# Edge-gated graph layer: thirteen blocks of neighbour rows fetched row by row from two other queues

## The chip, the cores and the metric

The kernel runs on one core of one Trainium2 chip. The metric is device time in microseconds (us). Lower is better.

## The reference

The inputs are 12,500 nodes `x` of 64 floats, 412,500 edges (`src`, `dst`, sorted by `dst`) with 32 attributes each, and the weights. In short:

```
h    = relu(layernorm(x))                    # 12500 x 64
h0   = edge_attr @ W0 + b0                   # 412500 x 64
t    = gelu(gelu(h0) @ W1 + b1) @ W2 + b2
s    = (h0 + t) @ W3 + b3                    # a score of 64 for each edge
msg  = h[src] * s
wV   = segment_sum(msg, dst) / max(count(dst), 1)
out  = x + wV @ Wo + bo
```

The gather `h[src]` reads one row of 256 bytes for each of the 412,500 edges, at an address that only the input knows.

## The kernel before

**Stages.** A prologue computes `h` for all nodes (VectorE and ScalarE) and writes it to the tensor `h_rows` in device memory (`h_dram` in the code). Beside it VectorE finds the least and greatest destination of each block. Then the edges go by in 403 blocks of 1024, that is 8 tiles of 128 edges (`NB`, `BLOCK`, `TILES`; the last block has 7 tiles). Near block 391 the nodes that are already complete are projected and written (`project_early`, `output_early`), and after the last block the rest.

**A block.** TensorE computes `h0` from the attributes (`first`, L480, 4 matmuls), the second layer (`second`, L488, 2), the score with its bias, its share of the attributes and of the second gelu (`last`, L494, L499, L503: 2, 4 and 8), and the sums over edges with one-hot destinations (`sums`, L514 and L521: 8 and 2). It does them staggered: in step b, `second(b)`, `first(b + 2)`, `sums(b - 3)`, `last(b - 1)`. ScalarE does two gelus of 128x512 for each block (L407 for `g1`, L413 for `g2`), in the order `g2(b)`, `g1(b + 2)`. VectorE multiplies the score by the gathered rows (`message`, L735, waiting at L734 for the score and for the rows), builds the one-hots (L726) and adds a window of 64 sums to `acc` (L852 to L863), for which it loads one register (L868). TensorE's loop is unrolled by 8 blocks. VectorE's is unrolled whole, in a branch that is taken when the destinations of every block lie within 64 nodes, as here; the other branch (`wide`) is not run.

**The gathers.** GpSimd issues one indirect DMA for each tile (`gather`, L349): 128 rows of 256 bytes of `h_rows`, at the 128 indices of the tile, into one of 16 slots of `rows` (`G_RING`). Ahead of block b + 16 it waits until the message of block b is done (its slot is free) and until the score of block b + 8 is done (`LAG`; the two waits of `gather_ahead`, L369 and L370). It so runs at most 8 blocks ahead of the scores. Indices of the first 32 blocks are loaded as they are, those of the others turned round by TensorE (`turn`). The first 6 blocks take `x` and normalise it in place.

**The other queues.** SyncE issues the loads. In the main loop that is two DMAs (L280) for each two blocks of attributes, into a ring of 8 blocks (`IN_RING`): after the score of block b + 1 it loads blocks b + 7 and b + 8. ScalarE issues DMAs only in the prologue (the stores of `h_rows`, L397).

**Memory.** `ln_sq` holds 2 x 25 x 64 floats for each partition for the layer norm. In the main loop, the first 8 of 25 rows of each half are the two one-hot buffers (`hot`). `acc` has 65 partitions, one for each feature and one for the count.

Of the kernel before, what the change touches and what calls it, by code (L numbers as in the profile page):

```python
# [30 lines left out]
D = 64  # L31
# [17 lines left out]
EPS = 1e-5  # L49

G_RING = 16
IDX_GROUP = 8
IDX_GROUPS = 4
IDX_FIRST = IDX_GROUP * IDX_GROUPS
# [26 lines left out]
def edge_gated_layer(nc, x, edges, src, dst, dst_rows, weights, out):  # L81

    with ExitStack() as ctx:
# [6 lines left out]
        def sem(name):  # L90
# [20 lines left out]
        acc = sb("acc", [DC, N + WIN])  # L111
# [10 lines left out]
        top = sb("top", [1, NB], I32)  # L122
        span = sb("span", [1, NB], I32)
# [5 lines left out]
        diag_i = sb("diag_i", [P, P], I32)  # L129
# [4 lines left out]
        rows = sb("rows", [P, G_RING, TILES, D])  # L134

        rows_i = rows[:, G_RING // 2:G_RING, :, :].rearrange("p (c k) t d -> p c (k t d)", c=CHUNKS
                                                             ).bitcast(I32)
        hot = ln_sq[:, :, 0:TILES, :]
        hot_b = hot[:, :, :, :].rearrange("p k t n -> p k (t n)").bitcast(BF16)
        msg = sb("msg", [P, 2, TILES, D])  # L140
        cnt_new = sb("cnt_new", [DC, 2, WIN])
        ones_b = sb("ones_b", [P, 1], BF16)
        fill = sb("fill", [P, 2])
# [48 lines left out]
        attr_in = [sem(f"attr_in{h}") for h in range(IN_RING // 2)]  # L192
        idx_in = [sem(f"idx_in{q}") for q in range(IDX_GROUPS)]
        gathered = [sem(f"gathered{s}") for s in range(G_RING)]
        h0_done = sem("h0_done")
        g1_done = sem("g1_done")
        h1_done = sem("h1_done")
# [44 lines left out]
        def uses(b, ring):  # L242

            return (b >> ring.bit_length() - 1) + 1

        def tiles_of(b):
            return LAST_TILES if isinstance(b, int) and b == NB - 1 else TILES
# [11 lines left out]
        @block.sync  # L259
        def _(sp):  # L260
            def load_idx(q):

                at = q * IDX_GROUP
                sp.dma_start(idx[:, at:at + IDX_GROUP, :],
                             src[at:at + IDX_GROUP, :, :].rearrange("b p t -> p b t")
                             ).then_inc(idx_in[q], 16)

            def load_src(c):

                first, n = chunk(c)  # L270
# [24 lines left out]
            sp.dma_start(wp[:, :], weights).then_inc(weights_in, 16)  # L295
            load_attr(0)
            load_idx(1)
            sp.dma_start(dst_i[:, :, :], dst).then_inc(dst_in, 16)
            for b in range(2, IN_RING, 2):
                load_attr(b)  # L300
            for q in range(2, IDX_GROUPS):
                load_idx(q)
            sp.dma_start(x_late[:, :, :], x[N_EARLY:N, :].rearrange("(t p) d -> p t d", p=NP)
                         ).then_inc(x_late_in, 16)

            sp.wait_ge(bounds_step, 1 + 2 * CHUNKS)
# [5 lines left out]
            sp.dma_start(top[:, :], bounds_dram[1:2, 0:NB]).then_inc(base_in, 16)  # L312

            sp.wait_ge(raw_ready, len(jobs) - LN_STEPS)
            for c in range(TURN_CHUNKS):
                load_src(c)

            for b in range(1, NB - IN_RING + 1, 2):
                sp.wait_ge(score_done, b + 1)
                load_attr(b + IN_RING - 1)  # L320

            for half in range(2):
                k0, k1 = half * len(groups) // 2, (half + 1) * len(groups) // 2
                c0, c1 = groups[k0][0], sum(groups[k1 - 1])
# [10 lines left out]
        def _(pool):  # L335
            pool.iota(iota_i[:, :], pattern=[[1, WIN]], base=0, channel_multiplier=0
                      ).then_inc(set_up, 1)
            pool.iota(diag_i[:, :], pattern=[[1, P]], base=0, channel_multiplier=-1
                      ).then_inc(diag_set, 1)

            def gather(b, s, table):
                slot = s % G_RING
                if s < IDX_FIRST and s % IDX_GROUP == 0:
                    pool.wait_ge(idx_in[s // IDX_GROUP], 16)
                if s >= IDX_FIRST and (s - IDX_FIRST) % P == 0:
                    pool.wait_ge(idx_ready, ((s - IDX_FIRST) // P + 1) * (TILES // TURN_TILES))

                for t in range(tiles_of(b)):
                    pool.indirect_dma_start(  # L349
                        rows[:, slot, t, :], None, table,  # L350
                        bass.IndirectOffsetOnAxis(ap=idx[:, s, t:t + 1], axis=0),
                    ).then_inc(gathered[slot], 16)
# [20 lines left out]
            for b in range(NB - G_RING):  # L373
                gather_ahead(b, b)


        @block.scalar
        def _(act):
# [71 lines left out]
            gelu_first(2, 2)  # L450
            gelu_first(3, 3)
            act.wait_ge(w_last_ready, 7)
            for b in range(2, NB):
# [203 lines left out]
        def _(dve):  # L657
# [20 lines left out]
            dve.tensor_scalar(diag[:, :], diag_i[:, :], 0.0, None, ALU.is_equal).then_inc(diag_ready, 1)  # L678

            def source(k):  # L680
                if k < LN_STEPS:
# [48 lines left out]
            def message(b, s):  # L730

                dve.wait_ge(score_done, b + 1)
                n = tiles_of(b)
                dve.wait_ge(gathered[s % G_RING], (uses(b, G_RING) - 1) * 16 * TILES + 16 * n)  # L734
                dve.tensor_tensor(msg[:, s % 2, 0:n, :],  # L735
                                  ps_s[s % 2][:, 0:n * D].rearrange("p (t d) -> p t d", d=D),
                                  rows[:, s % G_RING, 0:n, :], ALU.mult).then_inc(msg_done, 1)

            def rel_of(b):
                return dst_rel[:, one(b), :].rearrange("p o t -> p (o t)")  # L740
# [34 lines left out]

            dve.wait_ge(base_in, 32)
            chained(dve.tensor_tensor(span[:, :], top[:, :], base_b[0:1, :], ALU.subtract))
            chained(dve.tensor_reduce(widest[:, :], span[:, :], AX_X, ALU.max))  # L780
# [162 lines left out]
            with dve.Else():  # L943
# [9 lines left out]
                blocks_loop(dve, 2 + TURNS, NB, G_RING, wide)  # L953
                dve.sem_inc(acc_done, 1)
                output_early()

# [58 lines left out]
```

## Time and profile before

| | us |
|---|---|
| median of 3 runs | 4794.61 |
| lowest, highest | 4791.05, 4795.59 |
| the profiled execution | 4792.99 |
| its span, first to last instruction | 4791.2 |

The profile is of one execution. Its engines are TensorE (PE, with the weight loads apart as PEld), VectorE (DVE), ScalarE (ACT), GpSimd (POOL) and SyncE (SP). "Busy" leaves out waits, registers and the issuing of DMAs by SP and ACT, which stand as SPq and ACTq. The indirect DMAs of GpSimd do count as busy. TensorE's clock has two levels, 1.2 and 2.4 GHz; the granted clock is given as a share of 2.4. The page shows the same picture over the whole span: no stage but the first 3% stands out.

### The profile page before, as it was taken

The page shows a single profiled execution, that of the slowest core. Times are in us where ns is not written, and L with a number is a line of the kernel's source. Part 1 is how long each engine was busy: PE and PEld are TensorE (multiplying, and loading weights), DVE is VectorE, ACT ScalarE, POOL GpSimd, SP SyncE. Part 2 cuts the span into 40 slices and gives each one's busy share as a digit, 9 for nine tenths or more (in the row PEclk, how much of TensorE's full clock was granted, in tenths as well). Part 3 has the DMA queues.
Part 4 walks back from the last instruction along what each step waited for, and adds up shares of the span by engine and source line. Part 5 has one row for each costly group of instructions (what it writes and reads, how often), then busy time and mean ns, then how long its engine had stood idle before and what let it go on. Part 6 is the DMA issues. An engine that isn't in the chain of part 4 may idle for free.

```text
span 4791.2 us, 34896 instructions
## 1 busy us (share of the span) xinstructions
PE 3250.4 (68%) x12356; PEld 2122.2 (44%) x12357; DVE 1079.6 (23%) x2573; ACT 567.8 (12%) x838; POOL 3042.0 (63%) x3229
## 2 busy tenths in 40 slices
PE   2666666676666666766666666666677666666768
PEld 1444444444444444444444444444444444444446
DVE  5222222222222221222212222222222222222224
ACT  3111111111111111111111111111111111111100
POOL 6666666666666666666666666666666666666661
PEclk8877777777777777777777777777777777777777
DMA  5111111111111111111111111111111111111111
GB/s 133 34 34 33 34 36 34 34 33 34 34 34 33 36 34 34 33 36 34 34 34 33 34 34 33 34 33 36 34 34 34 35 34 33 32 35 34 34 34 36
DMA packets 169539, 174.68 MB, mean 36 GB/s; under 512 B 63905, under 2 KB 115618, under 8 KB 169088
## 3 DMA queue, kind: packets, MB, share of 16 engines
q0 software_dynamic: 103136, 105.82, 12.4%
q1 hardware_dynamic: 65704, 64.90, 4.8%
q10 hardware_dynamic: 616, 3.20, 0.2%
q14 instruction: 73, 0.60, 0.0%
q8 instruction: 10, 0.16, 0.0%
HBM read 167.28 MB, written 6.40 MB: 36 GB/s over the span
## 4 chain that ended last, share of the span: by engine, by line
PE 67%; issue 31%; DVE 1%; another core or an unknown queue 1%; DMA 0%; ACT 0%; SPq 0%; DVEq 0%
PE ps_sa L503 6%; PE ps_wb L514 6%; PE ps_wa L514 6%; PE ps_sb L503 6%; PE ps_sa L499 6%; PE ps_sb L499 5%; PE ps_sa L494 5%; PE ps_sb L494 5%; PE ps_h0a L480 5%; PE ps_h1b L488 5%; PE ps_h1a L488 5%; PE ps_h0b L480 5%; PE ps_wa L521 2%; PE ps_wb L521 2%
## 5 line engine op out<-in xcount | busy, mean ns | idle before, releaser
L349 POOL DMA_INDIRECT rows<-h_rows,idx x3175 | 2996.0, 944 | 1682.0 <-issue 927.6
L514 PE MATMUL ps_wa<-ln_sq,msg 128*128 128x128 f32 x1616 | 297.2, 303 | 337.1 <-issue 336.1
L514 PE MATMUL ps_wb<-ln_sq,msg 128*128 128x128 f32 x1608 | 297.1, 307 | 333.6 <-issue 330.3
L514 PEld LDWEIGHTS ps_wb<-ln_sq,msg 128*128 128x128 f32 x1608 | 266.5, 218 | 398.8 <-issue 387.8
L514 PEld LDWEIGHTS ps_wa<-ln_sq,msg 128*128 128x128 f32 x1616 | 265.9, 215 | 383.3 <-issue 371.9
L480 PE MATMUL ps_h0a<-attr,w_in 128*128 128x256 f32 x808 | 270.0, 439 | 181.7 <-issue 165.7
L503 PE MATMUL ps_sa<-w_gelu,g 128*128 128x128 f32 x1616 | 302.8, 326 | 122.3 <-issue 119.0
L503 PE MATMUL ps_sb<-w_gelu,g 128*128 128x128 f32 x1608 | 296.6, 323 | 127.5 <-issue 126.8
L413 ACT ACTIVATE g<-ps_h1b,wp 128x512 f32<-128x512 f32 x201 | 138.1, 687 | 1897.3 <-remote 1381.6
L503 PEld LDWEIGHTS ps_sa<-w_gelu,g 128*128 128x128 f32 x1616 | 277.9, 235 | 168.8 <-issue 153.7
L503 PEld LDWEIGHTS ps_sb<-w_gelu,g 128*128 128x128 f32 x1608 | 275.2, 234 | 171.8 <-issue 157.9
L852 DVE TENSOR_REDUCE cnt_new<-ps_wb 1x64 f32<-1x256 f32 x201 | 84.8, 422 | 1118.3 <-remote 639.0
L413 ACT ACTIVATE g<-ps_h1a,wp 128x512 f32<-128x512 f32 x202 | 138.8, 687 | 1663.1 <-remote 1155.2
L480 PEld LDWEIGHTS ps_h0a<-attr,w_in 128*128 128x128 f32 x808 | 181.2, 225 | 340.1 <-issue 309.6
L852 DVE TENSOR_REDUCE cnt_new<-ps_wa 1x64 f32<-1x256 f32 x202 | 85.3, 422 | 1082.1 <-remote 851.3
L499 PE MATMUL ps_sa<-w_attr,attr 128*128 128x256 f32 x808 | 280.4, 467 | 60.6 <-issue 59.9
L480 PE MATMUL ps_h0b<-attr,w_in 128*128 128x256 f32 x804 | 258.3, 437 | 88.3 <-issue 75.5
L488 PE MATMUL ps_h1b<-g,wp 128*128 128x512 f32 x402 | 267.7, 750 | 64.0 <-ACT g L407 47.3
L735 DVE TENSOR_TENSOR msg<-ps_sb,rows 128x512 f32<-128x512 f32 x201 | 138.5, 689 | 719.7 <-remote 453.2
L735 DVE TENSOR_TENSOR msg<-ps_sa,rows 128x512 f32<-128x512 f32 x202 | 139.1, 689 | 690.9 <-remote 564.1
L499 PE MATMUL ps_sb<-w_attr,attr 128*128 128x256 f32 x804 | 272.5, 459 | 31.8 <-issue 31.2
L494 PE MATMUL ps_sa<-b_last,wp 1*128 1x512 f32 x404 | 265.7, 734 | 39.8 <-issue 39.6
(103 smaller groups left out, 2664.5 us busy)
## 6 DMA issues: line engine op xcount, KB each, us to landing
attr<-in_edges SPq DMA_DIRECT2D x402, 128.0 KB
rows<-h_rows,idx POOLq DMA_INDIRECT x3175
xs<-in_x SPq DMA_DIRECT2D x4, 700.0 KB
h_rows<-ln_d ACTq DMA_DIRECT2D x4, 700.0 KB
dst_i<-in_dst SPq DMA_DIRECT2D x1, 1612.0 KB
rows<-in_dst_rows SPq DMA_DIRECT2D x4, 384.0 KB
out<-ln_d SPq DMA_DIRECT2D x1, 1530.0 KB
out<-ln_d SPq DMA_DIRECT2D x1, 1470.0 KB
```

Of the source, the lines that this page charges most:

```text
L349: pool.indirect_dma_start(rows[:, slot, t, :], None, table, bass.IndirectOffsetOnAxis(ap=idx[:, s, t:t + 1], axis=0),).then_inc(gathered[s ...
L413: act.activation(g2[:, s % 2, :], ps_h1[s % 2][:, :], ACT.Gelu, bias=wp[:, C_B1:C_B1 + 1]).then_inc(g2_done, 1)
L480: mm = pe.matmul(ps_h0[s % 2][:, j * 2 * P:(j + 1) * 2 * P], w_in[:, j, :], attr[:, s % IN_RING, :, :].rearrange("p k e -> p (k e)"), star ...
L488: pe.matmul(ps_h1[s % 2][:, :], w1, g1[:, s % 2, :], start=True, stop=True).then_inc(h1_done, 1)
L494: pe.matmul(ps_s[s % 2][:, :], one_row.to_broadcast([1, P]), b_last[0:1, :, :].rearrange("p t d -> p (t d)"), start=True, stop=False, skip ...
L499: pe.matmul(four, attr[:, s % IN_RING, k, :], w_attr[:, :].rearrange("p (j c) -> p j c", j=2), start=False, stop=False, skip_group_check=True)
L503: mm = pe.matmul(ps_s[s % 2][:, j * 2 * D:(j + 1) * 2 * D], g2[:, s % 2, j * P:(j + 1) * P], w_gelu[:, :], start=False, stop=(j == TILES / ...
L514: pe.matmul(window[0:m * D, 0:m * WIN], msg[:, s % 2, t:t + m, :].rearrange("p t d -> p (t d)"), hot[:, k, t:t + m, :].rearrange("p t n -> ...
L521: last = pe.matmul(window[D:DC, CNT:CNT + m], ones_b[:, :], hot_b[:, k, 2 * at + 1:2 * (at + m):2], start=(q == 0), stop=(q == 1), skip_gr ...
L735: dve.tensor_tensor(msg[:, s % 2, 0:n, :], ps_s[s % 2][:, 0:n * D].rearrange("p (t d) -> p t d", d=D), rows[:, s % G_RING, 0:n, :], ALU.mu ...
L852: return dve.tensor_reduce(cnt_new[D:DC, k, :], counts.rearrange("o (t n) -> o n t", n=WIN), AX_X, ALU.add)
```

## The change

Every 31st block (29, 60, ..., 401: 13 blocks) is a spare (`is_spare`). GpSimd no longer gathers it, and the ring of 16 slots is shared by the other 390 blocks (`place` numbers them). A spare's 1024 rows are fetched by single DMAs of 256 bytes from one row of `h_rows` to one partition, with the source address from a register. They go to two buffers, in rows 8 to 15 of each half of `ln_sq`, free in the main loop.

The indices of a spare lie on 32 partitions, 32 words each (`spare_idx`, in partitions 96 to 127 of the tensor that holds `acc`). SyncE loads them in the prologue with 13 DMAs, and VectorE multiplies them once by 256 to make byte addresses. A part is 32 rows: one load of 32 registers from one partition, then 32 DMAs. Of the 32 parts of a spare SyncE does the first 19, ScalarE the other 13. SyncE does whole parts ahead of each pair's attribute loads, up to a budget of 20 rows for each block. ScalarE issues 7 rows after each of its two gelus. From the third spare on both wait first for the message of the spare two before, whose buffer it takes. The message of a spare waits for all 1024 rows on a semaphore of its own.

`top`, `span` and `diag_i` move into free parts of other tensors. In the branch that isn't run, a loop is unrolled.

```diff
+PERIOD = 31
+SPARE_AT = PERIOD - 2
+SPARE_BUFS = 2
+LOADED = 32
+SP_PARTS = 19
+SP_ROWS = 20
+ACT_ROWS = 7
...
+        spare = ln_sq[:, :, TILES:2 * TILES, :]
+        spare_idx = acc_all[3 * PARTS:4 * PARTS, 0:SPARES * LOADED]...
...
+            for k in range(SPARES):
+                sp.dma_start(spare_idx[:, k, :],
+                             src[k * PERIOD + SPARE_AT, :, :].rearrange("(q r) t -> q (r t)", r=Q)
+                             ).then_inc(spare_idx_in, 16)
...
+            def spare_part(k, q):
+                if q == 0 and k >= SPARE_BUFS:
+                    sp.wait_ge(msg_done, (k - SPARE_BUFS) * PERIOD + SPARE_AT + 1)
+                _, at = nc.values_load_multi_w_load_instructions(
+                    spare_idx[q:q + 1, k, :], engines=(mybir.EngineType.SP,), ...)
+                for r in range(LOADED):
+                    p, t = q * Q + r // TILES, r % TILES
+                    sp.dma_start(spare_bytes[p:p + 1, k % SPARE_BUFS, t, :],
+                                 h_bytes[bass.ds(at[r], ROW_BYTES)].unsqueeze(0)).then_inc(spare_in[k], 16)
...
+            def spare_rows(b):
+                while parts_done[0] < len(parts) and (parts_done[0] + 1) * LOADED <= (b + 2) * SP_ROWS:
+                    spare_part(*parts[parts_done[0]])
+                    parts_done[0] += 1
-            for b in range(1, NB - IN_RING + 1, 2):
-                sp.wait_ge(score_done, b + 1)
-                load_attr(b + IN_RING - 1)
+            for b in range(1, NB, 2):
+                spare_rows(b)
+                if b + IN_RING - 1 < NB:
+                    sp.wait_ge(score_done, b + 1)
+                    load_attr(b + IN_RING - 1)
...
-            def gather_ahead(b, s):
-                pool.wait_ge(msg_done, b + 1)
-                pool.wait_ge(score_done, b + (G_RING - LAG + 1))
-                gather(b + G_RING, s + G_RING, h_dram)
+            ringed = [b for b in range(NB) if not is_spare(b)]
+            def gather_ahead(n):
+                pool.wait_ge(msg_done, ringed[n - G_RING] + 1)
+                pool.wait_ge(score_done, ringed[n - LAG] + 1)
+                gather(ringed[n], ringed[n], h_dram)
...
             for b in range(2, NB):
                 gelu_second(b, b)
+                spare_rows((b - 2) * 2 * ACT_ROWS)
                 if b + 2 < NB:
                     gelu_first(b + 2, b + 2)
+                spare_rows((b - 2) * 2 * ACT_ROWS + ACT_ROWS)
...
+                if is_spare(s):
+                    dve.wait_ge(spare_in[k], 16 * BLOCK)
+                    near = spare[:, k % SPARE_BUFS, :, :]
...
+            dve.tensor_scalar(spare_idx[:, :, :], spare_idx[:, :, :], ROW_BYTES, None, ALU.mult
+                              ).then_inc(spare_at_ready, 1)
```

## Rows read from the trace of the kernel before

**Rows 1.** The page: busy time by engine, and DMA queue 0 (packets, MB, share).
```profile
PE 3250.4 (68%) x12356; PEld 2122.2 (44%) x12357; DVE 1079.6 (23%) x2573; ACT 567.8 (12%) x838; POOL 3042.0 (63%) x3229
...
q0 software_dynamic: 103136, 105.82, 12.4%
```

**Rows 2.** The page: the chain that ended last, by engine.
```profile
PE 67%; issue 31%; DVE 1%; another core or an unknown queue 1%; DMA 0%; ACT 0%; SPq 0%; DVEq 0%
```

**Rows 3.** GpSimd's gathers by line, and its waits: us in total, times, longest.
```profile
L349 POOL DMA_INDIRECT rows<-h_rows,idx x3175 | 2996.0, 944 | 1682.0 <-issue 927.6 <-remote 375.7 <-DVE msg L735 361.7
...
POOL rows L349 <- remote: 375.7, 85, 5.5
POOL rows L349 <- DVE msg L735: 361.7, 85, 46.2
```

**Rows 4.** Timeline, GpSimd, 1942 to 2036 us: start, us, what [idle before].
```profile
1942.20 0.94 POOL L349 DMA_INDIRECT rows<-h_rows,idx  x1 [3.54 <-DVE msg L735]
...
1949.69 0.94 POOL L349 DMA_INDIRECT rows<-h_rows,idx  x1 [0.30 <-issue]
...
1970.92 0.94 POOL L349 DMA_INDIRECT rows<-h_rows,idx  x1 [0.30 <-issue]
1976.78 0.94 POOL L349 DMA_INDIRECT rows<-h_rows,idx  x1 [4.92 <-DVE msg L735]
...
2011.83 0.94 POOL L349 DMA_INDIRECT rows<-h_rows,idx  x1 [5.40 <-remote]
...
2035.12 0.94 POOL L349 DMA_INDIRECT rows<-h_rows,idx  x1 [3.61 <-DVE msg L735]
```

**Rows 5.** Timeline, TensorE, 1949 to 1978 us, some of its matmuls.
```profile
1949.79 1.02 PE L488 MATMUL ps_h1a<-g,wp 128*128 128x512 f32 x2
...
1955.72 1.02 PE L488 MATMUL ps_h1b<-g,wp 128*128 128x512 f32 x2
...
1961.20 0.27 PE L514 MATMUL ps_wa<-ln_sq,msg 128*128 128x128 f32 x1 [1.72 <-issue]
...
1975.93 1.87 PE L499 MATMUL ps_sa<-w_attr,attr 128*128 128x256 f32 x4 [2.49 <-issue]
```

**Rows 6.** Windows: stretch, us, busy (x instructions) by engine, clock, DMA share, GB/s.
```profile
1957.40:1972.00 14.60, 4.11 (x12) 2.17 (x12) 0.86 (x4) 0.69 (x1) 11.11 (x12) 0.68 0.14 27
1979.30:1991.00 11.70, 11.70 (x58) 7.98 (x58) 2.46 (x6) 1.38 (x2) 8.96 (x10) 0.98 0.14 27
4680.00:4710.00 30.00, 29.21 (x133) 29.21 (x133) 16.87 (x43) 0.00 (x0) 0.00 (x0) 0.50 0.00 1
110.00:4740.00 4630.00, 3183.51 (x12095) 2081.20 (x12094) 991.60 (x2434) 524.74 (x788) 2972.40 (x3150) 0.75 0.16 34
```

**Rows 7.** Four lines: duration in ns, least/median/most; first and last start.
```profile
L312 SPq DMA_DIRECT2D top<-block_bounds x1: 294/294/294, 53.4 to 53.4; - x1
...
L280 SPq DMA_DIRECT2D attr<-in_edges x404: 497/605/1537, 8.6 to 4744.7; - x135
...
L271 SPq DMA_DIRECT2D ln_d<-in_src x3: 336/339/440, 101.1 to 102.0; - x3
...
L868 DVEq TENSOR_LOAD <-base_b x403: 298/303/1608, 111.3 to 4781.9; - x135
```

**Rows 8.** ScalarE's gelus by line, one of four alike.
```profile
L413 ACT ACTIVATE g<-ps_h1b,wp x201: 687/687/689, 103.7 to 4766.5; 128x512 f32<-128x512 f32 x101
```

**Rows 9.** Timeline of SyncE's DMA issues, 40 to 52 us and near 2018.
```profile
40.93 4.79 SPq L303 DMA_DIRECT2D x_late<-in_x  x1
50.65 0.38 SPq L307 DMA_DIRECT2D block_bounds<-bounds  x1
...
2017.87 1.25 SPq L280 DMA_DIRECT2D attr<-in_edges  x2
```

**Rows 10.** VectorE's subtraction of the block bounds, one line.
```profile
L779 DVE TENSOR_TENSOR span<-top,base_b x1: 558/558/558, 101.0 to 101.0; 1x403 int32<-1x403 int32 x1
```

More of the change, by code:

```diff
@@ L51 @@
 G_RING = 16
+PERIOD = 31
+SPARE_AT = PERIOD - 2
+SPARES = len(range(SPARE_AT, NB, PERIOD))
+SPARE_BUFS = 2
+LOADED = 32
+PARTS = BLOCK // LOADED
+Q = LOADED // TILES
+SP_PARTS = 19
+SP_ROWS = 20
+ACT_ROWS = 7
+ROW_BYTES = 4 * D
 IDX_GROUP = 8
@@ L110, in edge_gated_layer @@
         y_late = sb("y_late", [NP, LATE_TILES, D])
-        acc = sb("acc", [DC, N + WIN])
+        acc_all = sb("acc", [P, N + WIN])
+        acc = acc_all[0:DC, :]
         ln_d = sb("ln_d", [P, 4, LN_ROWS, D])
@@ L121, in edge_gated_layer @@
         base_b = sb("base_b", [P, NB], I32)
-        top = sb("top", [1, NB], I32)
-        span = sb("span", [1, NB], I32)
+        top = ln_sq[0:1, 0, 2 * TILES:LN_ROWS, :].rearrange("p t d -> p (t d)")[:, 0:NB].bitcast(I32)
+        span = ln_sq[0:1, 1, 2 * TILES:LN_ROWS, :].rearrange("p t d -> p (t d)")[:, 0:NB].bitcast(I32)
         late = sb("late", [1, 1], I32)
@@ L194, in edge_gated_layer @@
         gathered = [sem(f"gathered{s}") for s in range(G_RING)]
+        spare_idx_in = sem("spare_idx_in")
+        spare_at_ready = sem("spare_at_ready")
+        spare_in = [sem(f"spare_in{k}") for k in range(SPARES)]
         h0_done = sem("h0_done")
@@ L244, in uses, with is_spare, place @@
             return (b >> ring.bit_length() - 1) + 1
+        def is_spare(s):
+            return s % PERIOD == SPARE_AT
+        def place(b):
+            return b - (b + PERIOD - 1 - SPARE_AT) // PERIOD
+        h_bytes = h_dram.rearrange("n d -> (n d)").bitcast(mybir.dt.uint8)
+        spare_bytes = spare[:, :, :, :].bitcast(mybir.dt.uint8)
         def tiles_of(b):
@@ L311, in _ @@
                          ).then_inc(base_in, 16)
-            sp.dma_start(top[:, :], bounds_dram[1:2, 0:NB]).then_inc(base_in, 16)
+            sp.dma_start(top, bounds_dram[1:2, 0:NB]).then_inc(base_in, 16)
             sp.wait_ge(raw_ready, len(jobs) - LN_STEPS)
@@ L316, in _ @@
                 load_src(c)
-            for b in range(1, NB - IN_RING + 1, 2):
-                sp.wait_ge(score_done, b + 1)
-                load_attr(b + IN_RING - 1)
+            sp.wait_ge(spare_at_ready, 1)
+            sp.wait_ge(h_out, 32 * LN_STEPS)
+            def spare_part(k, q):
+                if q == 0 and k >= SPARE_BUFS:
+                    sp.wait_ge(msg_done, (k - SPARE_BUFS) * PERIOD + SPARE_AT + 1)
+                _, at = nc.values_load_multi_w_load_instructions(
+                    spare_idx[q:q + 1, k, :], engines=(mybir.EngineType.SP,),
+                    min_val=0, max_val=(N - 1) * ROW_BYTES,
+                    skip_runtime_bounds_check_because="a source is a node, and the DMA checks its bounds")
+                for r in range(LOADED):
+                    p, t = q * Q + r // TILES, r % TILES
+                    sp.dma_start(spare_bytes[p:p + 1, k % SPARE_BUFS, t, :],
+                                 h_bytes[bass.ds(at[r], ROW_BYTES)].unsqueeze(0)).then_inc(spare_in[k], 16)
+            parts = [(k, q) for k in range(SPARES) for q in range(SP_PARTS)]
+            parts_done = [0]
+            def spare_rows(b):
[7 more added lines that the diff above has]
+                    load_attr(b + IN_RING - 1)
             for half in range(2):
@@ L365, in _ @@
                 gather(b, b, h_dram)
-            def gather_ahead(b, s):
-                pool.wait_ge(msg_done, b + 1)
-                pool.wait_ge(score_done, b + (G_RING - LAG + 1))
-                gather(b + G_RING, s + G_RING, h_dram)
-            for b in range(NB - G_RING):
-                gather_ahead(b, b)
+            ringed = [b for b in range(NB) if not is_spare(b)]
[3 more added lines that the diff above has]
+                gather(ringed[n], ringed[n], h_dram)
+            for n in range(G_RING, len(ringed)):
+                gather_ahead(n)
         @block.scalar
@@ L452, in _, with spare_rows @@
             act.wait_ge(w_last_ready, 7)
+            act.wait_ge(spare_at_ready, 1)
+            act.wait_ge(h_out, 32 * LN_STEPS)
+            rows_ahead = [(k, q, r) for k in range(SPARES) for q in range(SP_PARTS, PARTS) for r in range(LOADED)]
+            at = []
+            def spare_rows(first_row):
+                for k, q, r in rows_ahead[first_row:first_row + ACT_ROWS]:
+                    if r == 0:
+                        if q == SP_PARTS and k >= SPARE_BUFS:
+                            act.wait_ge(msg_done, (k - SPARE_BUFS) * PERIOD + SPARE_AT + 1)
+                        _, at[:] = nc.values_load_multi_w_load_instructions(
+                            spare_idx[q:q + 1, k, :], engines=(mybir.EngineType.Activation,),
+                            min_val=0, max_val=(N - 1) * ROW_BYTES,
+                            skip_runtime_bounds_check_because="a source is a node, and the DMA checks its bounds")
+                    p, t = q * Q + r // TILES, r % TILES
+                    act.dma_start(spare_bytes[p:p + 1, k % SPARE_BUFS, t, :],
+                                  h_bytes[bass.ds(at[r], ROW_BYTES)].unsqueeze(0)).then_inc(spare_in[k], 16)
             for b in range(2, NB):
                 gelu_second(b, b)
+                spare_rows((b - 2) * 2 * ACT_ROWS)
                 if b + 2 < NB:
                     gelu_first(b + 2, b + 2)
+                spare_rows((b - 2) * 2 * ACT_ROWS + ACT_ROWS)
         @block.tensor
@@ L733, in message @@
                 n = tiles_of(b)
-                dve.wait_ge(gathered[s % G_RING], (uses(b, G_RING) - 1) * 16 * TILES + 16 * n)
+                if is_spare(s):
+                    k = s // PERIOD
+                    dve.wait_ge(spare_in[k], 16 * BLOCK)
+                    near = spare[:, k % SPARE_BUFS, :, :]
+                else:
+                    slot = place(s) % G_RING
+                    dve.wait_ge(gathered[slot], (uses(place(b), G_RING) - 1) * 16 * TILES + 16 * n)
+                    near = rows[:, slot, 0:n, :]
                 dve.tensor_tensor(msg[:, s % 2, 0:n, :],
                                   ps_s[s % 2][:, 0:n * D].rearrange("p (t d) -> p t d", d=D),
-                                  rows[:, s % G_RING, 0:n, :], ALU.mult).then_inc(msg_done, 1)
+                                  near, ALU.mult).then_inc(msg_done, 1)
             def rel_of(b):
@@ L952, in _ @@
                     wide(2 + k, 2 + k)
-                blocks_loop(dve, 2 + TURNS, NB, G_RING, wide)
+                for b in range(2 + TURNS, NB):
+                    wide(b, b)
                 dve.sem_inc(acc_done, 1)
```

16 lines of the change are left out of this document (10 added, 6 removed).

## The prediction

> **What bounds the kernel now.** I read the page first. TensorE is busy 68% of the span and GpSimd 63%, and no other engine over 23% [rows 1]. The chain that ended last is TensorE for 67% and "issue" for 31%: it never leaves TensorE for a gather [rows 2]. That alone would say that fewer gathers buy nothing. The waits and the timeline say more.
>
> The 3175 gathers from `h_rows` take 944 ns each and follow one another with 0.30 us between; 1942.20 to 1949.69 holds six, so 1.248 us each and 9.98 us for the 8 of a block [rows 3, 4]. 403 blocks at that pace are 4022 us; the span is 4791. The difference is mostly GpSimd's own waits: 375.7 us in 85 and 361.7 us in 85, 737 us in all; one of 46.2 us is the projection, and the other 169 are 4.1 us each [rows 3]. They stand at the start of a block, where the gather waits for a score 8 blocks back: at 1942.20 (3.54 us), 1976.78 (4.92), 2011.83 (5.40), 2035.12 (3.61) [rows 4]. Between the starts behind them lie 34.58, 35.05 and 23.29 us, less the pause 29.7, 29.7 and 19.7: three, three and two blocks of gathers.
>
> What TensorE does between them is the point. Some matmuls follow closely: its matmul L488 starts at 1949.79 and, for the next block, at 1955.72, so a block takes 5.93 us, half of GpSimd's 9.98. Then, from about 1957.4, it crawls with no wait: single matmuls, as at 1961.20 with 1.72 us of "issue" before it, and at 1975.93 it goes on in fours [rows 5]. The windows put it in numbers: 58 matmuls in 11.7 us at clock 0.98; 12 in 14.6 us while GpSimd issues 12 gathers; and 133 in 30 us, though at the 1.2 GHz level (0.50), when GpSimd has nothing to issue [rows 6]. TensorE recovers 4 us after the last gather ahead of a pause (it ends at 1971.86, the fours begin at 1975.93 [rows 4, 5]), and falls back about 15 us after gathers resume (1942.20 to 1957.4; 1976.78 to past 1991.0). So the two engines work in a cycle of 2 or 3 blocks: gathers without a break, a crawl, GpSimd runs 8 blocks ahead and stops, TensorE makes up 2 to 3 blocks. The cycle is as long as its gathers plus a pause: 2 x 9.98 + 3.5 = 23.5, 3 x 9.98 + 5 = 34.9 us. In that sense the gathers set the pace, though every pause is a wait for TensorE. Why TensorE crawls beside gathers no row says; I use only that it does.
>
> **The change, part by part.**
> *13 of the 403 blocks leave GpSimd*: 104 gathers, 104 x 1.248 = 129.8 us of issue. Each falls in one cycle, whose gathers shrink by 9.98 us. That takes away crawl, not fast time: in the crawl TensorE does 12 matmuls in 14.6 us [rows 6] where a block has 30 (12,095 in 4630 us over 403 blocks, nearly), so 9.98 us of it were worth 8.2 matmuls, 0.27 block, and must be made up at 5.93 us a block: 1.6 us. Net 8.4 us for each, 13 x 8.4 = 109 us. Bounds: 11.8 us each (4630 us for the 3150 gathers of 394 blocks [rows 6], if a whole block vanished) is 153; nothing is the other bound (the pause grows by what the gathers shrink).
>
> *The ring of 16 holds the other 390 blocks*; the waits stay one ring and 8 gathered blocks back. Cost 0; beside a skipped block GpSimd may run 9 ahead, which gains at most one pause. Semaphores count the same.
>
> *SyncE issues 19 of 32 parts of each*: 247 parts, 7904 row DMAs, and 247 loads of 32 registers. No row shows a DMA from a register's address. The nearest is SyncE's `top`, one partition of 1.6 KB: 294 ns [rows 7], and 43 ns to the next (two attribute DMAs of 605 take 1.25 us [rows 9]), so 0.337 us. The dearest ordinary issue is the attribute load, 605 ns [rows 7]: 0.65 us with its gap. I take 0.337, since a row of 256 bytes is like `top`. A load of one register on VectorE takes 303 ns [rows 7]. 32 at once lie between that and 32 x 0.303 = 9.7 us. I take 3 us: one instruction, but something for each word. A part then costs 32 x 0.337 + 3 = 13.8 us, and SyncE 247 x 13.8 + 402 attribute DMAs x 0.648 = 3409 + 260 = 3669 us. It has from 102 us (after its three index loads [rows 7]) to some 50 us before the end, about 4530, so it is 81% full. That hides it: attribute loads are issued 7 blocks ahead and needed 3 to 5 blocks later, over 18 us even in a fast stretch, against at most two parts, 27.6 us, ahead of one; in a mean block of 11.5 us (4521 over 394), 5 blocks are 57. Cost 0, and the point where cover ends is a part of (4530 - 260) / 247 = 17.3 us.
>
> The Trainium skill ("Runtime: NRT & Kernel Launch", Instruction fetch mechanics) puts register loads from HBM at about 200 ns a register even in bulk. No run here shows it, and these loads are from SBUF; by it a part would be 10.8 + 6.4 = 17.2 us and SyncE just full, with the time still near my forecast.
>
> *ScalarE issues 13 parts of each*: 169 x 13.8 = 2332 us beside 806 gelus x 0.687 = 554 us [rows 8], 63% of 4580. Per block 14 rows and 14/32 of a load, 6.0 us, with the gelus 7.4 us. That is over the fast block's 5.93, so it falls behind by 1.5 us a block for 2 or 3 blocks. TensorE uses the second gelu one block later and the first two blocks later; that lead of over 5.9 us hides 3 to 4.5 us. Cost 0 to 3 us per cycle (169 cycles, 0 to 507 us if that lead weren't there); I take 0. Queued behind ScalarE's rows are only its gelus, and its own wait is for the message two spares earlier, 31 blocks old by then.
>
> *The message of a spare waits for 1024 rows.* SyncE's budget completes block 29's rows at its step 29, one part after score 28, 13.8 us, about one mean block; ScalarE's 416th row falls at its step 31, just ahead of the sums of block 29. For blocks 29, 60 and 91 this may be late by a few us; later budgets run ahead by 0.6 block per spare on SyncE. VectorE stands at that wait with its additions and one-hots behind it, and TensorE's sums behind them. I take 2 us for each of the three, 6 us in all, of which GpSimd's lead hides nothing; 0 to 20.
>
> *The prologue.* 13 index loads on SyncE (13 x 0.35 = 4.6 us) lie between 45.72, where the load of `x_late` has been issued, and 50.65, where it waits for bounds [rows 9]. If they run over, the block bounds come later, which VectorE uses at 101.0 only [rows 10]. VectorE's multiplication of 416 words is like its subtraction of 403, 0.56 us [rows 10], on the path: 0.6 us. `span`, `top` and the table of differences move at no cost, and the unrolled other branch does not run. The tail: block 401 is a spare, so 7 of the last 15 gathers remain behind the projection, inside the 13 above.
>
> **The sum**, against the profiled execution's 4793.0 us (span 4791.2 and 1.8 around it): 4793 - 109 + 6 + 1 = 4691. The median of the runs shown is 1.6 us above, so 4692 us.
>
> **The rivals.**
> *SyncE becomes the bound (slower).* If 32 rows and a load cost over 17.3 us, SyncE can't keep up, attribute loads and spares come late and all else waits. The time is 102 + 260 + 50 + 247 parts: at 18 us 4858, at 19 us 5105; with loads at 9.7 us (20.5 a part) 5476; with rows at 0.65 us and a load at 0.3 (21.1) 5624. For it: neither price has a row, and the margin is 3.5 us on 13.8. Against: the two nearest rows, together 11.1 us.
>
> *The pause grows by what the gathers shrink (no change).* TensorE is the bound, the chain is right, and a skipped block makes GpSimd wait 10 us longer: 4793 + 7 = 4800 at most. For it: the chain, and that the 170 pauses wait for TensorE. Against: TensorE's 12 matmuls in 14.6 us end with the gathers, not with a wait of its own. This is also how the change would fail to do what it says.
>
> *Rows do to TensorE what gathers do (slower).* 34 row DMAs per block from two other queues go on in GpSimd's pauses. If TensorE's recovery waits for them too, each of 169 pauses grows: by 2.5 us, some two thirds of what TensorE needs now after the last gather, that is 422 us, and the time is 4691 + 422 = 5113. It decides if recovery comes 0.6 us later on average (109 / 169). Against: attribute loads of 256 KB lie in fast stretches (2017.87) without a mark [rows 9]. For: the gathers' own 103,136 packets fill 12.4% of 16 engines, 92 ns a packet [rows 1].
> The Trainium skill ("DMA: Bandwidth & Descriptors", Why a DMA increments its semaphore by 16 and not by 1) says that a DMA over one partition runs on one engine, the lowest-numbered. No run before the change shows it. By that rule 13,312 rows and their completions, 26,624 x 92 ns = 2450 us, would fall on one engine: half of its time, and the last share of each gather later, which leans to this rival.
>
> **How the numbers follow.** Forecast 0.61, SyncE the bound 0.20, no change 0.10, rows like gathers 0.09. The forecast's own range is 4635 (153 saved, nothing late, the pause shorter) to 4765. For 8 in 10 I leave out the upper half of the slower cases: 4635 to 4980. A measurement of this kernel tells 0.2% (10 us) from no change. Faster by more: 0.61. Within: 0.08 of the third case. Slower: 0.20 + 0.09 + 0.02 = 0.31.
>
> **What would show it.** GpSimd with 3119 gathers at 944 ns; around each spare a cycle about 8 us shorter; some 160 to 170 pauses of about 4 us, not longer. SyncE's row DMA at 0.3 to 0.4 us and a load at 1 to 6 us; the last row of SyncE before 4640. VectorE's wait at a spare's message within a few us. ScalarE's gelus no later than TensorE needs them. The prediction is wrong if a part of SyncE takes over 17.3 us, if TensorE's fast block gets longer than 5.93 us, or if TensorE's recovery moves well past 4 us after the last gather.

## The result, and the profile after

| kernel | median us | lowest to highest | runs |
|---|---|---|---|
| before | 4794.30 | 4790.12 to 4799.24 | 10 |
| after | 5712.93 | 5692.44 to 5758.70 | 10 |

The ratio is 1.193, with a 95% interval of 1.190 to 1.196: 919 us slower, where 102 us faster was forecast. The time also lies outside the range of 4635 to 4980. The profiled execution of the kernel after spans 5705.9 us.

The page of the kernel after: busy time by engine, and the chain that ended last by engine and line.

```profile
PE 2996.1 (53%) x12356; PEld 2038.1 (36%) x12357; DVE 1085.1 (19%) x2573; ACT 584.5 (10%) x838; POOL 2943.3 (52%) x3125
...
SPq 61%; issue 36%; PE 2%; DVE 0%; DMA 0%; another core or an unknown queue 0%; DVEq 0%
```

Before, this chain was 67% TensorE [rows 2]. Now it is SyncE's queue, and TensorE is 2% of it. Next the page's row of the gathers, and the waits of all engines, the two longest and GpSimd's and VectorE's: us in total, times, longest.

```profile
L413 POOL DMA_INDIRECT rows<-h_rows,idx x3071 | 2897.3, 943 | 2693.6 <-DVE msg L829 1635.5
```

```profile
PEld ps_h0a L567 <- DMA attr<-in_edges: 2577.5, 166, 37.8
PE ps_h0a L567 <- DMA attr<-in_edges: 2438.6, 160, 37.0
POOL rows L413 <- DVE msg L829: 1635.5, 254, 49.5
```

104 gathers from `h_rows` went, as foreseen (3175 to 3071 [rows 3]), and one still takes 943 ns. But TensorE now waits 2439 us for attribute loads, in 160 waits. Before, it had no such wait worth a row. ("remote", further down, is a releaser that the profile can't name.) GpSimd's waits for messages follow from that: 361.7 us in 85 [rows 3] became 1635.5 us in 254.

SyncE itself waits for almost nothing. These are its longest waits: us in total, times, longest.

```profile
SPq L390 <- DVE y_late L937: 37.5, 1, 37.5
SPq L310 <- PE ps_sb L590: 27.8, 1, 27.8
SPq L360 <- DVE msg L829: 3.7, 3, 1.7
```

L310 is the attribute load. It waits for a score once in 198 times: to all the other steps SyncE comes late. What fills its queue is seen from its lines: duration in ns, least/median/most, first and last start. L366 is a row (the register's address costs an instruction of its own, MOVE, ahead of the DMA), L360 SyncE's load of 32 registers, L530 ScalarE's.

```profile
L366 SPq MOVE ln_sq<-h_rows x7904: 1/29/1471, 104.6 to 5662.7; - x198
L366 SPq DMA_DIRECT2D ln_sq<-h_rows x7904: 1/225/1598, 104.8 to 5662.8; - x198
...
L360 SPq TENSOR_LOAD <-acc x247: 16/2300/2425, 102.7 to 5646.2; - x124
...
L530 ACTq TENSOR_LOAD <-acc x169: 3/2302/2466, 108.2 to 5471.9; - x169
```

By the medians a part is 32 x 0.32 + 2.3 = 12.6 us, less than the 13.8 that I forecast. But from the start of each load to the start of what follows its 32 rows the 247 parts take 12.0 us at the least, 20.2 in the median and 21.5 in the mean, 5309 us together. With 102.7 us ahead of the first, 252.6 us of attribute issues and 41.6 us of other things that is 5706 us, the whole span. So a row is sometimes at its price and sometimes far above. The timelines show when. First SyncE's, 1985 to 2060 us, then GpSimd's starts after a pause in the same stretch (those 0.30 us behind the one before left out, but for the last one ahead of the next pause): start, us, what, count, [idle before].

```profile
1995.72 28.13 SPq L366 DMA_DIRECT2D ln_sq<-h_rows  x32
2023.90 1.27 SPq L310 DMA_DIRECT2D attr<-in_edges  x2
2027.66 19.88 SPq L366 DMA_DIRECT2D ln_sq<-h_rows  x32
2047.59 1.28 SPq L310 DMA_DIRECT2D attr<-in_edges  x2
```

```profile
1985.57 0.94 POOL L413 DMA_INDIRECT rows<-h_rows,idx  x1 [7.92 <-DVE msg L829]
...
1998.03 0.94 POOL L413 DMA_INDIRECT rows<-h_rows,idx  x1 [2.78 <-DVE msg L829]
...
2016.75 0.94 POOL L413 DMA_INDIRECT rows<-h_rows,idx  x1 [0.30 <-issue]
2021.95 0.94 POOL L413 DMA_INDIRECT rows<-h_rows,idx  x1 [4.26 <-remote]
```

32 rows take 28.13 us in one part and 19.88 in the next. Cut to two stretches, SyncE's timeline shows both speeds in one part, the first beside gathers that have run on since 1998.03, the second behind the last of them (2016.75 to 2017.69).

```profile
2007.40 9.21 SPq L366 DMA_DIRECT2D ln_sq<-h_rows  x5
2020.17 3.68 SPq L366 DMA_DIRECT2D ln_sq<-h_rows  x10
```

5 rows in 9.21 us, then 10 rows in 3.68. The first DMA of the 10 is still slow (0.70 us); the others follow from 2020.87, 3.2 us after the end of the last gather. Instruction by instruction, the MOVE of the first stretch at 2008.113 is followed by its DMA at 2008.814 and that one by the next MOVE at 2010.292: steps of 0.70 us or about twice that. ScalarE's rows do the same at the same times:

```profile
2008.93 6.29 ACTq L535 DMA_DIRECT2D ln_sq<-h_rows  x7
...
2022.24 1.86 ACTq L535 DMA_DIRECT2D ln_sq<-h_rows  x6
```

This is the crawl of TensorE in [rows 5] (1.72 us of "issue" before one matmul) and [rows 6] (12 matmuls in 14.6 us), on two more engines. Over the whole trace, 4889 of SyncE's steps from one row's DMA to the next are under 0.4 us (1385 us together), and 2815 lie from 0.4 to 3 us (3379 us, 1.20 us each).

### The profile page after: what moved, and what is told of

The parts are those of the page before. It is cut to its first block, busy times and chain, and to the rows that moved or that the text cites. A ratio compares the mean times of both kernels' runs of the same rounds, so it can differ in the third digit from the quotient of the medians.

```text
span 5705.9 us, 61838 instructions
## 1 busy us (share of the span) xinstructions
PE 2996.1 (53%) x12356; PEld 2038.1 (36%) x12357; DVE 1085.1 (19%) x2573; ACT 584.5 (10%) x838; POOL 2943.3 (52%) x3125
## 4 chain that ended last, share of the span: by engine, by line
SPq 61%; issue 36%; PE 2%; DVE 0%; DMA 0%; another core or an unknown queue 0%; DVEq 0%
SPq L366 49%; SPq L360 8%; SPq L310 3%; PE ps_h1a L643 0%; PE ps_h1b L643 0%; SPq L328 0%; SPq L337 0%; PE ps_sb L586 0%; PE ps_sb L581 0%; PE ps_wb L601 0%; PE ps_h0a L567 0%; PE ps_wa L601 0%; PE ps_sb L590 0%; PE ps_sa L586 0%; PE ps_sa L581 0%
## 5 line engine op out<-in xcount | busy, mean ns | idle before, releaser
L413 POOL DMA_INDIRECT rows<-h_rows,idx x3071 | 2897.3, 943 | 2693.6 <-DVE msg L829 1635.5
L567 PE MATMUL ps_h0a<-attr,w_in 128*128 128x256 f32 x808 | 359.4, 590 | 2506.3 <-DMA attr<-in_edges 2438.6
L601 PEld LDWEIGHTS ps_wb<-ln_sq,msg 128*128 128x128 f32 x1608 | 336.8, 291 | 55.7 <-issue 28.0
L473 ACT ACTIVATE g<-ps_h0a,wp 128x512 f32<-128x512 f32 x202 | 138.8, 687 | 1603.7 <-PE ps_h0a L567 1101.7
L581 PE MATMUL ps_sb<-b_last,wp 1*128 1x512 f32 x402 | 283.5, 791 | 0.0
L586 PEld LDWEIGHTS ps_sb<-w_attr,attr 128*128 128x128 f32 x804 | 165.4, 228 | 221.9 <-issue 204.1
L586 PE MATMUL ps_sa<-w_attr,attr 128*128 128x256 f32 x808 | 232.2, 409 | 10.2 <-issue 10.2
L601 PE MATMUL ps_wa<-ln_sq,msg 128*128 128x128 f32 x1616 | 217.0, 278 | 31.1 <-DVE msg L829 24.8
L601 PEld LDWEIGHTS ps_wa<-ln_sq,msg 128*128 128x128 f32 x1616 | 215.2, 194 | 43.3 <-issue 32.9
L473 ACT ACTIVATE g<-ps_h0b,wp 128x512 f32<-128x512 f32 x201 | 138.1, 687 | 848.5 <-issue 782.9
```

The source lines that it names most:

```text
L413: pool.indirect_dma_start(rows[:, slot, t, :], None, table, bass.IndirectOffsetOnAxis(ap=idx[:, s, t:t + 1], axis=0),).then_inc(gathered[s ...
L473: act.activation(g1[:, s % 2, :], ps_h0[s % 2][:, :], ACT.Gelu, bias=b0).then_inc(g1_done, 1)
L567: mm = pe.matmul(ps_h0[s % 2][:, j * 2 * P:(j + 1) * 2 * P], w_in[:, j, :], attr[:, s % IN_RING, :, :].rearrange("p k e -> p (k e)"), star ...
L581: pe.matmul(ps_s[s % 2][:, :], one_row.to_broadcast([1, P]), b_last[0:1, :, :].rearrange("p t d -> p (t d)"), start=True, stop=False, skip ...
L586: pe.matmul(four, attr[:, s % IN_RING, k, :], w_attr[:, :].rearrange("p (j c) -> p j c", j=2), start=False, stop=False, skip_group_check=True)
L601: pe.matmul(window[0:m * D, 0:m * WIN], msg[:, s % 2, t:t + m, :].rearrange("p t d -> p (t d)"), hot[:, k, t:t + m, :].rearrange("p t n -> ...
```

## The experiments

The theory: while gathers go without a break, every engine's instructions slow to about 0.7 us each. So SyncE is the bound, although its instructions are cheap. The rivals: the rows' transfers crowd the gathers or the DMA engines; the loads of registers are too dear; the spares do not help in the first place.

**1. The spares alone.** Spare blocks are not gathered, no row is fetched, and the message of a spare multiplies what its buffer holds.

```diff
-            parts = [(k, q) for k in range(SPARES) for q in range(SP_PARTS)]
+            parts = []
-            rows_ahead = [(k, q, r) for k in range(SPARES) for q in range(SP_PARTS, PARTS) for r in range(LOADED)]
+            rows_ahead = []
-                    dve.wait_ge(spare_in[k], 16 * BLOCK)
```

> The changed kernel without any row DMA or register load: GpSimd skips the 13 blocks, VectorE multiplies by what lies in the spare buffers and waits for no rows. The rows of the 13 blocks are left out of the computation. Theory 1 (SyncE's issue is the bound of the changed kernel; the gathers set the pace otherwise): 8.4 us less for each spare than the kernel before, 4685 us, at most 153 less, 4640. Theory 2 (TensorE is the bound and the pause grows by what the gathers shrink): 4794 us, no change.

Measured: 4662.93 us (before in the same call 4789.14), ratio 0.9731 [0.9715, 0.9748]. The waits of GpSimd:

```profile
POOL rows L413 <- DVE msg L828: 371.8, 83, 50.6
...
POOL rows L413 <- remote: 363.2, 85, 5.5
```

126 us for 13 spares, 9.7 us each. The pauses are as many and as long as before (375.7 and 361.7 us, 85 each [rows 3]). The gain is there; the rival of the growing pause is out.

**2 and 3. One queue's rows at a time.** In the first ScalarE fetches nothing, in the second SyncE; the message waits for the rows that are fetched. The other rows are missing.

```diff
-            rows_ahead = [(k, q, r) for k in range(SPARES) for q in range(SP_PARTS, PARTS) for r in range(LOADED)]
+            rows_ahead = []
-                    dve.wait_ge(spare_in[k], 16 * BLOCK)
+                    dve.wait_ge(spare_in[k], 16 * SP_PARTS * LOADED)
```

> SyncE's 19 parts of each spare alone, ScalarE's 13 parts are not fetched (left out of the computation). Theory 1 (SyncE is the bound, each of its instructions slowed by the gathers, whatever ScalarE does): 5650 to 5720 us, as the changed kernel, with parts of about 21 us. Theory 2 (it takes the rows of both queues, 34 a block, on the same DMA engine): clearly under that, near 5250, the loss in proportion to the 19 of 32 parts.

> ScalarE's 13 parts of each spare alone, SyncE's 19 parts are not fetched (left out of the computation). Theory 1 (SyncE's full queue makes all the loss): within 50 us of the kernel that only skips, 4685 to 4740 us. Theory 2 (rows slow TensorE or the gathers through the DMA engines or ScalarE's gelus come late): 5000 to 5200 us, the loss in proportion to 13 of 32 parts.

Measured: SyncE's alone 5601.82 us, ratio 1.1687 [1.1626, 1.1747]; ScalarE's alone 4745.11 us, 0.9909 [0.9893, 0.9926]. A wait of each, SyncE's rows first:

```profile
PE ps_h0a L567 <- DMA attr<-in_edges: 1722.5, 135, 32.0
```

```profile
PE ps_h1b L575 <- ACT g L473: 141.4, 42, 11.0
```

SyncE's part alone makes nearly all of the loss, 939 us over experiment 1. ScalarE's costs 82 us, in part as late gelus. The first is 48 us under my range for theory 1, the second 5 us above it; theory 2 is far off in both.

**4. The gathers away.** GpSimd gathers the first 16 blocks only, and no message waits for a gather after them; all else is experiment 2. Beside it the kernel before with the same cut.

> As SyncE's rows alone (5602 us), but GpSimd gathers nothing after the first 16 blocks; VectorE multiplies by what lies in the slots (left out of the computation). Theory 1 (gathers slow SyncE's instructions): a part at 32 x 0.32 + 2.3 = 12.5 us, 247 parts + attribute loads + ends, near 3500 us, with no row at over 0.5 us. Theory 2 (SyncE is slow through its own rows): near 5600 us.

> The kernel before, but GpSimd gathers nothing after the first 16 blocks; VectorE multiplies by what lies in the slots (left out of the computation). Theory 1 (TensorE crawls because of the gathers): 403 blocks near 5.94 us, 2500 to 2700 us, no crawl. Theory 2 (TensorE's crawl is its own, by its use or its clock): 4000 us or more.

Measured, one run each: 3631.18 us with SyncE's rows, 2587.07 without spares. SyncE's timeline near 2000 us in the first:

```profile
2005.20 10.15 SPq L366 DMA_DIRECT2D ln_sq<-h_rows  x32
2015.40 1.25 SPq L310 DMA_DIRECT2D attr<-in_edges  x2
2019.09 23.00 SPq L366 DMA_DIRECT2D ln_sq<-h_rows  x64
```

Without gathers 32 rows take 10.15 us, and a part (counted as above) 12.4 us at the least, 12.8 in the median and 13.0 in the mean. The same 7904 rows, with the same transfers, run at the price of their medians. SyncE's queue is full here too (247 parts are 3223 us of the span of 3629), which is why 3631 is above 2587; and it is above the 3500 that I expected. The windows of the second, us, then busy (x instructions) by engine, clock, DMA share and GB/s:

```profile
1000.00:1100.00 100.00, 100.00 (x509) 69.77 (x508) 41.45 (x102) 22.99 (x34) 0.00 (x0) 1.00 0.07 21
```

The same stretch of the kernel before:

```profile
1000.00:1100.00 100.00, 66.57 (x256) 42.74 (x255) 19.48 (x48) 11.51 (x18) 65.67 (x71) 0.77 0.17 33
```

Without gathers TensorE does 509 matmuls in 100 us and never crawls: 5.9 us a block, the fast block of [rows 5]. Beside 71 gathers it does 256. From 200 us on, 1177 of TensorE's steps from one matmul to the next are within some 4% of 0.70 us or of two, three or four times that in the kernel before; none is without gathers, and 34 are with SyncE's rows but no gathers. So the crawl comes from the gathers, and SyncE's is the same crawl.

**5 to 8. What in a row costs.** All have 13 spares and leave ScalarE's rows out. 5 fetches from fixed addresses: one DMA for a row, neither MOVE nor load. 6 keeps the load of 32 registers and puts two semaphore increments in place of each row's MOVE and DMA. 7 and 8 have no load, and one or two increments for a row. From 6 to 8 the spares' rows are missing, in 5 they are other rows. The edit of 5 and of 6:

```diff
-                _, at = nc.values_load_multi_w_load_instructions(...)
-                                 h_bytes[bass.ds(at[r], ROW_BYTES)].unsqueeze(0)).then_inc(spare_in[k], 16)
+                                 h_bytes[bass.ds(((q * LOADED + r) * 20 + k) * ROW_BYTES, ROW_BYTES)].unsqueeze(0)).then_inc(spare_in[k], 16)
```

```diff
-                    sp.dma_start(spare_bytes[p:p + 1, k % SPARE_BUFS, t, :],
-                                 h_bytes[bass.ds(at[r], ROW_BYTES)].unsqueeze(0)).then_inc(spare_in[k], 16)
+                    sp.sem_inc(spare_in[k], 8)
+                    sp.sem_inc(spare_in[k], 8)
```

> As SyncE's rows alone (5602 us), but the 7904 row DMAs read from fixed addresses: no load of registers and no register move, one instruction for each row and not two. The rows are not the spare's (left out of the computation). Theory 1 (a limit on instructions, shared by all engines, while the gathers go; each instruction counts once): half the instructions, SyncE no longer the bound, 4700 to 4780 us. Theory 2 (each DMA issued beside gathers costs 1.2 us however it is addressed): 7904 x 0.6 us on average and more, SyncE stays the bound, 5100 to 5500 us.

> As SyncE's rows alone (5602 us), but each row DMA is replaced by two increments of the same semaphore on SyncE: the loads of 32 registers stay, no row is moved (left out of the computation), two instructions for each row. Theory 1 (instructions count, not DMAs): well above the kernel that only skips (4663), with SyncE at 0.7 us an instruction beside gathers, 5000 to 5600 us. Theory 2 (the DMAs cost, through the queue or the DMA engine): 4663 to 4700 us.

> As sync_fixed_rows (13 spares, 7904 rows by SyncE, no loads of addresses), with each row DMA replaced by one increment of the same semaphore: one instruction for one, and no transfer, so that the spares' messages multiply stale rows. Theory that each recorded instruction takes its share of a budget common to all engines while the gathers go on: 7904 x 6.0 to 7.5 ns is 47 to 59 us over the 4663 without rows, so 4710 to 4722, and the rest of what the fixed rows cost (some 30 of 85 us) belongs to the DMAs. If instructions count alone, and the DMA's transfer nothing, it is as the fixed rows, against the kernel before 0.984. Rival, that the transfers and their completions on the DMA engines cost: 4663 to 4675, ratio 0.973 to 0.976. The increments should come 0.7 us apart beside the gathers' last microseconds and some 17 ns apart elsewhere.

> The same with two increments for each row, 15,808 instructions on SyncE, still no transfer. Shared budget: twice the cost of one increment, 95 to 119 us over 4663, so 4758 to 4782 (ratio 0.993 to 0.998). Rival (transfers cost, instructions don't): 4663 to 4680 again. If the cost is the bursts in which SyncE holds back its own attribute loads, TensorE's waits for attributes show it and the time rises faster than in proportion.

| for each row, on SyncE | instructions | us | ratio to before | SyncE's waits for a score, us |
|---|---|---|---|---|
| nothing (experiment 1) | 0 | 4662.93 | 0.9731 [0.9715, 0.9748] | 3434 |
| one increment (7) | 7904 | 4691.07 | 0.9793 [0.9767, 0.9819] | 1277 |
| one DMA, fixed address (5) | 7904 | 4748.48 | 0.9848 [0.9829, 0.9867] | 158 |
| two increments (8) | 15,808 | 4880.85 | 1.0186 [1.0163, 1.0209] | 80 |
| two increments and loads (6) | 15,808 + 247 | 4942.13 | 1.0245 [1.0228, 1.0262] | 69 |
| MOVE, DMA and loads (2) | 15,808 + 247 | 5601.82 | 1.1687 [1.1626, 1.1747] | 29 |

(Experiments 5 and 6 ran beside a before of 4826.32 us, 7 and 8 beside 4789.49, 1 and 2 beside 4789.14; compare the ratios.)

The line of the first increment in 8, and SyncE's waits in 8 and in 7:

```profile
L362 SPq EVENT_SEMAPHORE  x7904: 1/17/1411, 102.2 to 4832.3; - x198
```

```profile
SPq L310 <- PE ps_sb L586: 66.4, 13, 42.8
...
SPq L310 <- remote: 11.3, 5, 10.6
```

```profile
SPq L310 <- remote: 893.8, 78, 25.5
SPq L310 <- PE ps_sb L585: 234.3, 44, 58.4
SPq L310 <- PE ps_sa L585: 148.6, 20, 11.6
```

An increment takes 17 ns in the median and moves no data. 15,808 of them are 0.27 ms of work, yet they fill SyncE's queue of 4.8 ms: steps of 0.6 to 1.6 us between instructions, some 4380 of them, sum to 3830 us. TensorE then waits 451.5 us for attributes, where with one increment it had no such row. So transfers are not needed for the slowdown, and the number of instructions on a queue counts, whatever they move. My own expectation failed three times here. One increment cost less than I wrote (0.62% of 4790 is 30 us, not 47 to 59). Two did not cost twice that but 218 us, because at about that number SyncE's queue is full (the last sentence of that expectation is what came: waits for attributes, and a time out of proportion). And two increments with the loads (6) took 4942 us, under the 5000 to 5600 of my theory 1. So the number alone does not decide: as many instructions, but MOVE and DMA (2), lose 0.144 of 4790 us, 690 us, more than (6). How much of that is their plain length (0.25 against 0.034 us) and how much longer stalls is not separated. The transfers as such are not it: in (5) the same number of rows of the same size is moved beside the gathers, for 0.0055 or 26 us more than one increment each (7). Nor are the loads of registers, by themselves: (6) and (8) differ by them, 0.0059 or 28 us. It is what all of it adds up to on one queue: in the table, the time runs away once SyncE has no waits left.

**9. Half the density.** A spare every 62 blocks, so six, with half the rows for each block; all rows are fetched and the result is whole.

```diff
-PERIOD = 31
+PERIOD = 62
-SP_ROWS = 20
-ACT_ROWS = 7
+SP_ROWS = 10
+ACT_ROWS = 4
```

> The full change at half the rate: every 62nd block is a spare (6 instead of 13), SyncE's budget is 10 rows a block, ScalarE's 4 after each gelu. Theory 1: SyncE needs 114 parts of about 21 us, 2400 us, and is never the bound; the time is the one before less 6 x 8.4, 4740 to 4760 us. Theory 2 (rows cost TensorE in proportion, with no threshold): half of the loss, about 5250 us.

Measured: 4811.87 us, ratio 1.0061 [1.0039, 1.0084], above my expected range. The waits of SyncE and TensorE:

```profile
SPq L310 <- remote: 226.9, 13, 32.9
SPq L310 <- PE ps_sb L590: 209.1, 20, 65.5
```

```profile
PE ps_h0a L567 <- DMA attr<-in_edges: 53.2, 13, 12.4
```

SyncE has room again (436 us of waits in these two rows), and attribute waits are down to 53 us. Yet six spares, worth 6 x 9.7 = 58 us, cost 81 us: 13.5 us for each. So the change does not pay at half its density either. Two things were not as I expected. A part took 33.6 us in the mean, not 21, so its price is no constant. And the cost is not in waits for attributes: TensorE's crawl begins 12.2 us after a pause of the gathers ends, in the median, against 14.8 in experiment 1. In experiments 3, 5 and 7, where TensorE has no row of waits for attributes, it is 12.7, 12.5 and 12.7. More instructions beside the gathers thus leave TensorE a shorter fast stretch; that this makes the whole cost there is argued, not shown.

## Why the prediction was wrong, point by point

- **The gain of a spare: right.** 8.4 us each was forecast, 9.7 measured (experiment 1), within the bounds of 0 and 11.8. The cycle of gathers and pauses was read rightly.
- **The plain prices: right.** A row is 0.32 us for 0.337, a load 2.3 us for 3.0, a part without gathers 12.8 us for 13.8. On the load the Trainium skill ("Runtime: NRT & Kernel Launch", Instruction fetch mechanics) would have 32 x 0.2 = 6.4 us; its figure is for HBM, and the load from on-chip memory here measured 2.30 us, 72 ns a register.
- **The step that failed: "SyncE issues 19 of 32 parts", 13.8 us a part and so 81% full.** A part took 21.5 us in the mean. I multiplied prices of instructions that stood alone, or in the prologue, by their number, as if SyncE were immune to what TensorE shows in [rows 5]. I had written that no row says why TensorE crawls, and still held the crawl to be TensorE's own. One row spoke against that: the longest of 404 attribute issues is 1537 ns against a median of 605, and of VectorE's register loads 1608 against 303 [rows 7]. The largest durations on idle queues were, as it now seems, samples of the same stall.
- **SyncE as the bound: the rival at 0.20 that came true, through another cause.** I let it depend on dear rows or dear loads. Its formula holds: 102 + 260 + 50 + 247 x 21.5 = 5722 us, against 5713. But both prices were low; the stretch came from the gathers beside them. Its chance was too small, for the margin of 3.5 us on 13.8 stood against a stall that I knew on one engine.
- **"Cost 0" for ScalarE: wrong in size.** It cost 82 us by itself (experiment 3), inside the bounds of 0 and 507. Beside the gathers its rows go at about 0.7 us an instruction, so seven rows are some 9.8 us (an estimate; the seven shown above took 6.29), ahead of a gelu that TensorE needs.
- **The lateness of spare messages, 6 us, and the prologue, 1 us: hidden by the rest.** VectorE waited 146.6 us for spare rows in 5 waits, beside TensorE's 2439 us for attributes. What they would cost on their own was not run.
- **Rows do to TensorE what gathers do: not what happened.** Without gathers, 7904 rows leave SyncE's own speed unhurt, and TensorE takes 34 slow steps (experiment 4). Its price was wrong as well: 92 ns a packet, 2450 us, is the mean of the gathers' packets, half of 2048 bytes (175 ns) and half of 4. ScalarE's queue, before and after (packets, MB, share of 16 engines):

```profile
q10 hardware_dynamic: 616, 3.20, 0.2%
```

```profile
q10 hardware_dynamic: 11432, 4.61, 0.3%
```

5408 rows added 10,816 packets, so two for each row: one of 256 bytes, 15.8 ns in the mean, and one of 4 bytes, 9.0 ns. For 13,312 rows that is 0.33 ms in all. The gathers' packets of 2048 bytes took 175 ns in the mean before and 176 after, so the rows did not crowd them. By the rule quoted from the Trainium skill ("DMA: Bandwidth & Descriptors", Why a DMA increments its semaphore by 16 and not by 1) the rows would crowd one engine. That each row's data is a single packet agrees with one engine; which one, no run shows.

The rival was near the truth in one point: instructions beside the gathers do slow TensorE, by an earlier crawl (experiment 9) and not by a later recovery.

- A reader of the Trainium skill ("Perfetto Trace Analysis", DMA Optimizations) may take from it that DMAs can be balanced over Sync, Scalar and GpSimd where making descriptors is the bound. The page says "may help", and here it did not: 13 of 403 blocks moved, and the time rose by 19%.

**Where the 919 us are.** The spares gained 126 us. SyncE's rows alone cost 939 us over that, ScalarE's 82; together they cost 1050, 29 us more than the two alone (5 us of the sum is the difference between the two medians of before). Nearly all of it is one thing: a queue that issues 16,055 instructions for rows and loads, mostly beside gathers, holds back the attribute loads that stand in the same queue behind them.

**No complete version was faster than the kernel before.** A spare gains 9.7 us and costs 13.5 at half density. ScalarE's 13 of 32 parts cost 82 / 13 = 6.3 us for each spare, which scaled to all 32 is 15.5. With one instruction for a row (experiment 5, 19 of 32 parts) the ratio difference to experiment 1 is 0.0117, 56 us or 4.3 for each spare, scaled 7.3: that might gain some 2 us a spare, an estimate. But it needs an address in the DMA without the MOVE, and that was not tried.

## What to carry to other kernels

Before you move work to an idle queue, ask whether its instructions are as fast at that time as elsewhere: look at the longest durations and at "issue" idles of every engine in the stretch, not at the medians. Where indirect DMAs of GpSimd run without a break, as here, count 0.7 us, or twice that, for each instruction on any queue while the crawl lasts, and let no needed load stand behind a long run of them in the same queue. And if one engine crawls for a reason that no row gives, find out by one experiment (its neighbour taken away) whether the reason is shared, before any sum is built on it.

## What the runs showed of the hardware

- **The gathers slow the instructions of other engines.** Beside gathers without a break SyncE, ScalarE and TensorE step at 0.70 us or multiples of it, semaphore increments (17 ns) and MOVEs (29 ns) too. In the two places shown they run at full speed 3.2 and 4.1 us after the end of the last gather. Without gathers the kernel before takes 2587 us instead of 4826 beside it (its results then lack them).
- **The slowdown starts after some work, not at once.** From the first gather behind a pause to the start of TensorE's crawl (the first matmul that starts 0.55 us or more ahead of the next and 2.2 us or more ahead of the fourth behind it, looked for from 3 us on) the medians are 14.8 us and 166 instructions, begun by all engines together, in the kernel before; 14.8 and 168 in experiment 1; 12.7 and 177 with ScalarE's rows alone; 12.5 and 166 with fixed rows; 12.7 and 171 with one increment; 12.2 and 183 with six spares. The count varies less than the time, which looks like a common store that fills. But with two increments and in the kernel after, where TensorE also waits for attributes, the spread is too wide to tell (the middle half of the cases is 162 to 171 instructions before, 110 to 180 after), and the costs above are not in proportion to the count. What is shared stays open. So does whether recording plays a part: every execution on record has a span and a granted clock from its own records, so no run here shows the time without recording.
- **TensorE's clock** was granted at 1.00 (the 2.4 GHz level) through the window without gathers, where TensorE was busy throughout, and at 0.77 in the same window before, where it was busy for 67 of 100 us.
- A DMA from a register's address is two instructions on the queue, MOVE and DMA, 29 and 225 ns.
